# Two instead of three groups of rows sent to their experts inside the second low-rank layer

## The diff under test

One constant: how many of the four groups routed inside the low-rank layer gpsimd also sends there. Before, groups 0 to 2 are sent inside `lora_ffn` and groups 3 to 6 in `shared_and_dispatch`; after, groups 0 and 1 in the former and 2 to 6 in the latter. What is routed where (`ROUTED_FIRST`) stays, and so does the late group. The second expert layer is called with (0, 0) and is untouched.

```diff
 LATE_GROUPS = 1
-ROUTED_FIRST, SENT_FIRST = 4, 3
+ROUTED_FIRST, SENT_FIRST = 4, 2
 ROWS_AHEAD, Y_WAYS, DESTS = 6, 3, 12
```

## The computation

```python
x = x + 0.5 * _L0_ffn_ref(_layernorm(x, axis=-1), ...)   # the second low-rank layer
x = x + 0.5 * _L1_ffn_ref(_layernorm(x, axis=-1), ...)   # the first expert layer

# in _L1_ffn_ref
logits = jnp.einsum('ed,btd->bte', gate_w, x)
scores = jax.nn.sigmoid(logits) + gate_b
weights, indices = jax.lax.top_k(scores, TOP_K)          # TOP_K = 4 of 16 experts
weights = weights / weights.sum(-1, keepdims=True)
shared_out = jax.nn.silu(x @ w1_shared) * (x @ w3_shared) @ w2_shared
...
return shared_out + routed_out
```

## Baseline

| | before |
|---|---|
| time, median of 3 | 1858.79 us (1857.66 to 1858.88) |
| the profiled execution's own time | 1864.47 us |
| its span | 1862.3 us |
| PE busy | 1445.1 us (78%) |
| DVE busy | 1324.8 us (71%) |
| ACT busy | 848.2 us (46%) |
| POOL busy | 654.5 us (35%) |
| POOL, sends into x_slots from the early rows | 224 issues, mean 978 ns |
| transfers issued by gpsimd (software queue) | 73.44 MB, 11.6% of 16 engines' span |

### Its profile

How to read it: one execution, slowest core, us unless ns; L and a number is a source line. 1 busy time by engine, 2 the same in 40 slices (tenths; PEclk the granted TensorE clock), 3 DMA queues, 4 the chain that set the end, 5 groups by cost and what they waited for, 6 DMA issues and landing times. The chain is left out here.

```text
span 1862.3 us, 35254 instructions
## 1 busy us (share of the span) xinstructions
PE 1445.1 (78%) x9600; PEld 1131.9 (61%) x9600; DVE 1324.8 (71%) x3888; ACT 848.2 (46%) x2160; POOL 654.5 (35%) x855
## 2 busy tenths in 40 slices
PE   3979899999867789099999938887860099999930
PEld 3968433333756656099999934444640089999930
DVE  6755577777459675578888858995870478888858
ACT  1224566666212255256666623233550166666620
POOL 0000243343202766434444420000777534444420
PEclk9989899999978899599999978998995589999975
DMA  4018534443010245744444454101463444444457
GB/s 126 1 48 258 155 97 93 92 95 68 1 29 36 109 146 176 230 126 133 131 129 136 133 204 168 46 1 43 154 216 134 165 122 132 129 137 134 131 208 280
DMA packets 167400, 230.40 MB, mean 124 GB/s; under 512 B 66070, under 2 KB 124150, under 8 KB 166134
## 3 DMA queue, kind: packets, MB, share of 16 engines
q1 hardware_dynamic: 133414, 141.83, 27.3%
q0 software_dynamic: 26112, 73.44, 11.6%
q10 hardware_dynamic: 7760, 13.64, 1.9%
HBM read 134.42 MB, written 103.28 MB: 128 GB/s over the span
## 5 line engine op out<-in xcount | busy, mean ns | idle before, releaser
L1294 POOL DMA_INDIRECT y_rows<-moe_routed_place,work x288 | 275.7, 957 | 331.7 <-DVE moe_routed_place L1349 318.1
L915 POOL DMA_INDIRECT x_slots<-moe_early_rows,moe_slot_i x224 | 219.0, 978 | 380.2 <-DVE moe_slot_i L1003 307.0
L679 DVE TENSOR_SCALAR at_w<-at_s 128x1024 f32<-128x1024 f32 x144 | 174.9, 1223 | 68.2 <-PE at_s L698 67.6
L1368 PE MATMUL moe_routed_ps_h<-moe_w_hi,moe_routed_xT_hi 128*128 x576 | 211.8, 368 | 0.0
L649 ACT ACTIVATE at_w<-at_s,threshold 128x1024 f32<-128x1024 f32 x144 | 160.7, 1116 | 90.3 <-PE at_s L698 90.3
L1361 PE MATMUL moe_routed_ps_x<-ident,moe_late_rows 128*128 128x128 f32 x384 | 74.9, 277 | 150.7 <-DMA moe_late_rows<-x_slots 150.7
L1368 PE MATMUL moe_routed_ps_h<-moe_w_hi,moe_routed_xT_lo 128*128 x576 | 187.4, 325 | 0.0
L1368 PE MATMUL moe_routed_ps_h<-moe_w_lo,moe_routed_xT_hi 128*128 x576 | 187.3, 325 | 0.0
L1386 PE MATMUL moe_routed_ps_y<-moe_w_hi,moe_routed_hT_hi 112*128 x576 | 186.1, 323 | 1.2 <-DVE moe_routed_hT_hi L1342 1.2
L1310 ACT COPY moe_routed_first<-moe_routed_ps_h 128x176 f32<-128x176 f32 x288 | 88.3, 307 | 155.8 <-PE moe_routed_ps_h L1368 155.8
L719 PE MATMUL at_o<-at_w,at_v 128*32 128x512 f32 (+3 forms) x1536 | 156.2, 502 | 0.1
(11 more groups left out here) (277 smaller groups left out, 3528.7 us busy)
## 6 DMA issues: line engine op xcount, KB each, us to landing
moe_late_rows<-x_slots SPq DMA_DIRECT2D x192, 128.0 KB, 2.2
parts<-pr_parts SPq DMA_DIRECT2D x16, 1024.0 KB, 6.1
sm_sm_combine_rows<-y_rows SPq DMA_DIRECT2D x32, 512.0 KB, 7.9
moe_routed_place<-x_slots SPq DMA_DIRECT2D x96, 128.0 KB, 2.3
moe_w_lo<-in_w SPq DMA_DIRECT2D x64, 176.0 KB, 2.5
combine_rows<-y_rows SPq DMA_DIRECT2D x16, 512.0 KB, 9.7
combine_rows<-y_rows ACTq DMA_DIRECT2D x16, 512.0 KB, 12.7
Q<-parts SPq DMA_DIRECT2D x96, 64.0 KB, 2.6
```

The source lines that it names most:

```text
L679: evacuate(dve, it, k, 1, lambda out, s: nc.vector.tensor_scalar(out, s, -THRESHOLD, 0.0, ALU.add, ALU.max))
L915: self.nc.gpsimd.indirect_dma_start(out=self.x_slots[:, :], out_offset=bass.IndirectOffsetOnAxis(ap=self.slot_i[:, g, j, k:k + 1], axis=0) ...
L1294: nc.gpsimd.indirect_dma_start(out=y_dram[:, :], out_offset=bass.IndirectOffsetOnAxis(ap=dest[i % DESTS], axis=0), in_=y[i % Y_WAYS], in_o ...
L1368: last = nc.tensor.matmul(ps_h[q][:, 0:2 * HID], a[q][:, k, :], of_expert(w13[b], k, expert_of[n]), start=(m == 0), stop=(m == len(terms) ...
```

## On the chip

The kernel needs nearly the same time, 0.33% more.

| | before | after |
|---|---|---|
| time, median | 1857.48 us (1857.05 to 1858.88, 6 runs) | 1864.24 us (1861.89 to 1867.05, 6 runs) |
| ratio, 95% interval | | 1.0033 (1.0021 to 1.0045) |
| span of the profiled execution | 1862.3 us | 1861.0 us |
| dispatch block, SyncE's first issue in it to its first issue in the next | 106.53 us | 112.57 us |
| the block that follows, to SyncE's first load of rows for the experts | 29.69 us | 29.11 us |

The change costs about 6 us. The two spans don't show it: the profiled execution of before took 1864.47 us by itself and was 2.6 us behind that of after already when the dispatch block began, from stages that the change doesn't touch. So the blocks are compared, each from its own start.

A forecast was written before the change was run, and what follows sets the result against it. The second-layer weight transfer was taken to end the dispatch stage, hiding 20 us of added issue in a 22 us gap; sharing the engines would cost 2 to 4 us, giving 1861.5 us, 8 times in 10 between 1858 and 1867.

The forecast's parts named there:

- the low-rank layer gains nothing: Second low-rank layer's block: VectorE sets its end, so gpsimd finishing about 20 us earlier there gains nothing.
- eighty sends keep their pace: Dispatch stage: sends at 0.96 us plus 0.30 us each, from 656.30, end near 758.
- The step that failed: End of the dispatch stage: the weight transfer sets it, so 20 us of added issue fit a gap of 22 us.
- The price of the shared engines: Dispatch stage: about eleven sends beside the weights add up to 4.0 us of engine time; next stage 2 to 4 us later.
- The rival that gpsimd itself ends the stage: Dispatch stage: weight packets hold up rows, gpsimd stalls behind its queue, ends some 10 us late: 1869 us; no separate chance.
- the range of 1858 to 1867: Whole kernel: time in us expected to lie there 8 times in 10, around 1861.5 us.
- Within 0.2%: Whole kernel: time within 0.2% of before, a small loss, chance 0.54; slower by over 0.2% had 0.40.

## Review

### Why the prediction was right in its range and wrong in its cause

The main cause of the 6 us is gpsimd's drain, an instruction that the program has at the end of gpsimd's part of the dispatch block. Moving sixteen sends there makes gpsimd end its issue 18.6 us later, counted from the block's start (102.6 us in place of 84.0), and behind its last send stands a drain whose length goes with the sends issued since the drain before it. Four block ends without a competing load took 3.04, 6.84, 8.13 and 9.44 us from the last send for 32, 80, 96 and 112 sends: 0.08 us for each and about 0.5 us fixed. Beside the second-layer weights the 80 sends of the changed kernel took 9.95 us. Before, the drain for 64 sends, some 5.6 us by this sum, was over long before the weights came in and cost nothing: without it the block took 106.05 us against 106.53. After, the weights are there and every other engine waits 5.7 us more for gpsimd. With that one drain taken out of the changed kernel the block went from 112.57 us to 107.53 us, against 106.53 before the change.

- That the low-rank layer gains nothing was right. VectorE ends that block, and from TensorE's first transpose in it to the start of the dispatch block it took 126.4 us before and 126.5 us after. The room was smaller than it looked, though: VectorE ended 5.0 us after gpsimd's last send there, and by the same sum the drain for 48 sends takes 4.3 us of it (an estimate).
- That eighty sends keep their pace and end about 102 us after the first was right: 653.72 to 755.66.
- The step that failed: the stage doesn't end on gpsimd, so the added 20 us of issue fit into the gap of 22 us between its last send and the next stage. The issue fits. But the gap was measured as if gpsimd were free once it has issued, and the drain was put at nothing: for 64 sends about 5.6 us of it lay inside that gap, and 80 sends need more. The trace of before held the clue in a place that the change doesn't touch: the second layer's dispatch block ends 9.44 us after gpsimd's last send with every other engine idle.
- The price of the shared engines was mis-sized and put on the wrong side. It was to be 2 to 4 us more for the weights, from 4.0 us of engine time. Without the drain the block ended 1.0 us later than before. It is the sends that are slowed: they landed in 8.5 us in place of 2.5. The Trainium skill, page DMA: Bandwidth & Descriptors, section on queues, rings and completion order, says that each DMA engine takes turns between its queues packet by packet. The trace agrees as far as both transfers went on side by side (from 740.9 to 765.6 us SyncE's queue held 57.9% of the engines' time and gpsimd's 23.5%); it does not show the turns. The slow landing goes with a longer end of gpsimd: 9.95 us with the weights beside it, 6.84 us with the weights issued early.
- The rival that gpsimd itself ends the stage, some 10 us late, was the right one, by another way than it was told: it did not stall while issuing (0.96 us and 0.30 us to the last send), it stalled behind the last, and the block ended 6.0 us later.
- The time, 1864.24 us, lay inside the range of 1858 to 1867, but that is in part luck: the range was wide enough for a cost that the prediction didn't have. The median moved by 6.8 us (6.1 by the ratio) where 2 to 4 were forecast. Within 0.2% was called likeliest and missed; the ratio's interval, 1.0021 to 1.0045, begins just above that.

Two further runs hold the cause against its rivals. Sending one group ahead, so that 96 sends and their drain come long after the weights, gave a block end 8.13 us after the last send, where waiting for a landing would take about 2.5 us, and 1882.4 us in all. And taking the drain out of the dispatch block helped in neither kernel: the next block's drain then came behind 80 or 96 sends in place of 16 and took 5.2 and 6.5 us longer, so that even the kernel before went to 1863.22 us. The time since the last drain was nearly the same in these two, 131.8 and 133.2 us, so it is the sends that count.

What the drain does with each send stays open; its length by their number is shown, and that it is longer beside a competing transfer. The rule holds for these sends and not for every indirect transfer: in the block of the experts, where gpsimd issues 144 of them more slowly and its program waits for their landing, the block ends 4.67 us (second layer) or 5.73 us (first) after the last, and not the 12 us that the rule would give.

### What to carry to other kernels

When work is moved on an engine that only issues transfers, look for what stands behind its last issue: here a block's end cost about 0.5 us and 0.08 us for each send since the last drain, on the path as soon as gpsimd is the last to finish. Place the sends so that this falls under another engine's work or another wait, as it did before the change under VectorE's last rows and under the load of the weights. Removing the drain in one place gained nothing here while a later one, with nothing to hide it, took over its share, and splitting it into three gained nothing either (112.94 us for the block against 112.57). Where gpsimd's own program waited for its transfers, 144 of them left a short end; whether such a wait would shorten the drain behind the sends was not tried.

### What was not expected of the hardware

- The drain's length by number: 3.04, 6.84, 8.13 and 9.44 us from the last send to the next block for 32, 80, 96 and 112 sends, but 4.67 and 5.73 us for the 144 indirect transfers of the experts' results.
- It runs while the DMA engines are silent: in the kernel after they stop at about 761.5 us and the next block begins at 765.61; in the second layer of the kernel before they stop at about 1451 us and the next block begins at 1459.78.
- A load of 4 MB and the short rows of eleven sends side by side: the load was 1.0 us later, the rows landed 8.5 us after their issue in place of 2.5.
